# Layer 1 of a packed graph kernel: where the transposed row one-hots come from, and where in a step the edge sum stands

**Profile.** The page is one execution under the profiler, slowest core; times in us unless marked ns, Lnnn a source line. Parts: engine busy times, 40 slices in busy tenths (PEclk is TensorE's granted clock), DMA queues, the critical chain, the costliest instruction groups (busy, mean ns, idle before and its releaser), DMA issues. The chain is left out here.

```text
span 1419.5 us, 29612 instructions
## 1 busy us (share of the span) xinstructions
PE 1281.0 (90%) x9841; PEld 1117.5 (79%) x9900; DVE 1143.7 (81%) x2230; ACT 925.9 (65%) x2476; POOL 374.7 (26%) x708
## 2 busy tenths in 40 slices
PE   7982989899999999999999885999999999999867
PEld 6872666788888888888888774888888888888767
DVE  4874879688897978888888643899899898989867
ACT  5762767555566565556655213888888888888746
POOL 2002436233343434434333000001000110001076
PEclk9995999999999999999999998999999999999979
DMA  4310777999989998989999775977777777877244
GB/s 137 91 36 6 288 295 276 339 330 339 332 322 344 339 336 328 341 328 336 333 337 333 266 265 185 384 277 270 274 278 273 278 274 275 275 266 273 69 118 121
DMA packets 141200, 374.91 MB, mean 264 GB/s; under 512 B 15988, under 2 KB 74996, under 8 KB 141044
## 3 DMA queue, kind: packets, MB, share of 16 engines
q1 hardware_dynamic: 141044, 372.95, 73.2%
HBM read 236.26 MB, written 136.64 MB: 263 GB/s over the span
## 5 line engine op out<-in xcount | busy, mean ns | idle before, releaser
L777 POOL CAST b_put_b<-b_hi 128x8 fp32r<-128x8 f32 x64 | 87.5, 1367 | 373.0 <-ACT b_grs L976 341.7
L1234 PE MATMUL wide<-W2c,c_h 128*128 128x128 f32 x1280 | 173.9, 275 | 2.9
L1234 PEld LDWEIGHTS wide<-W2c,c_h 128*128 128x128 f32 x1280 | 170.1, 193 | 3.3
L839 PEld LDWEIGHTS bank<-b_wt,b_SITl 128*128 128x128 f32 x1280 | 156.4, 190 | 17.9 <-DVE b_wt L1054 13.7
L839 PE MATMUL bank<-b_wt,b_SITl 128*128 128x136 f32 x1280 | 160.1, 280 | 11.3 <-DVE b_wt L1054 11.3
L1054 DVE TENSOR_TENSOR b_wt<-bank,b_aT 128x512 f32<-128x512 f32 (+1 forms) x192 | 103.6, 594 | 79.9 <-PE bank L864 79.9
L1205 POOL TENSOR_SCALAR c_bb<-bet,deg 128x128 f32<-128x128 f32 x64 | 50.5, 806 | 412.1 <-DVE c_res L1424 412.1
L1001 DVE SCALAR_TENSOR_TENSOR b_rl<-duo,b_rh 128x512 fp32r<-128x512 f32 (+1 forms) x192 | 114.2, 599 | 41.8 <-ACT b_rh L922 40.7
L1364 DVE TENSOR_REDUCE c_var<-c_ysq 128x4 f32<-128x512 f32 (+1 forms) x192 | 113.4, 591 | 42.0 <-ACT c_ysq L1293 41.8
L922 ACT ACTIVATE b_rh<-duo 128x512 fp32r<-128x512 f32 (+1 forms) x192 | 101.2, 527 | 38.9 <-PE duo L546 35.5
L1286 ACT ACTIVATE c_h<-bank,b1c 128x512 f32<-128x512 f32 (+1 forms) x192 | 118.9, 619 | 10.5 <-PE bank L1224 7.1
(11 more groups left out here) (244 smaller groups left out, 3325.8 us busy)
## 6 DMA issues: line engine op xcount, KB each, us to landing
si_d<-b_SI SPq DMA_DIRECT2D x64, 640.0 KB, 3.3
sj_d<-b_SJ SPq DMA_DIRECT2D x64, 640.0 KB, 4.7
sit_d<-b_SIT SPq DMA_DIRECT2D x64, 640.0 KB, 4.4
b_SJl<-sj_d SPq DMA_DIRECT2D x64, 640.0 KB, 5.5
b_SITl<-sit_d SPq DMA_DIRECT2D x64, 640.0 KB, 6.3
c_SJ<-sj_d SPq DMA_DIRECT2D x64, 640.0 KB, 5.1
c_SI<-si_d SPq DMA_DIRECT2D x64, 640.0 KB, 6.4
c_SIT<-sit_d SPq DMA_DIRECT2D x64, 640.0 KB, 4.0
```

What stands on the lines that cost most here:

```text
L839: d = pe.matmul(ring[1][:, 0:W], SITl[:, ob, j, :], wt[:, ob, j, :], start=(j == 0), stop=(j == TILES - 1))
L1234: d = pe.matmul(bY[k][:, a:a + P], h[:, k, a:a + P], e.W2c[:, :], start=False, stop=(j == last))
```

**Timings so far.**

| what | value |
|---|---|
| time, median of 3 (lowest to highest) | 1421.6 us (1419.33 to 1424.59) |
| the profiled execution: its own time, its span | 1421.24 us, 1419.5 us |
| TensorE, VectorE, ScalarE, GpSimd busy, share of the span | 90%, 81%, 65%, 26% |
| 500 to 800 us (layer 1): TensorE, VectorE, ScalarE busy of 300 us | 286.07, 250.72, 173.11 us |
| same stretch: granted TensorE clock, DMA share, GB/s | 1.00, 0.90, 330 |
| first and last weighting (L1054) | 257.1 and 864.9 us |
| one compare of SJ (L513), one weighting (L1054), one `bend` (L1001), 512 wide or 256 | 591, 594, 599 ns mean |
| one scan of the softmax (L1012, half of a graph group) | 1503 ns mean |
| batch of four graphs (L1061, L1063, L1067, L1073, L551, L553) | 343, 692, 692, 678, 675, 692 ns |

**Task.**

```python
def _L1_gnn_ref(h, adj_mat, W_l, W_r, w_attn):      # h 64x128x128, adj 64x128x128, 8 heads of 16
    g_l = (h @ W_l.T).reshape(b, n, H, F)
    g_r = (h @ W_r.T).reshape(b, n, H, F)
    g_sum = g_r[:, :, None, :, :] + g_l[:, None, :, :, :]
    e = jnp.einsum('bijhf,f->bijh', jax.nn.leaky_relu(g_sum, SLOPE), w_attn)
    e = jnp.where(adj_mat[..., None] == 0, -jnp.inf, e)
    a = jax.nn.softmax(e, axis=2)
    attn_res = jnp.einsum('bijh,bjhf->bihf', a, g_r)
    return jax.nn.leaky_relu(attn_res.reshape(b, n, H * F), SLOPE)
```

**Patch.**

- SIT is no longer made from SI by ten TensorE transposes and three ScalarE copies at the end of a step, nor loaded back for layer 1. VectorE makes it at the step in which the graph is weighted, with one compare of `number1` with a row number for each edge (`rowno`, made once in steps 4 and 6), between the weighting and `bend(2)`. It is still stored, three steps later than the rest, for layer 2.
- The edge sum moves from behind the first two gathers of the next step to the end of the step that weights the graph, in the place of the transposes.
- The numbering of columns takes the banks in the order 1, 2, 0; the copy of the edge sum's result leads ScalarE's step; a load's buffer is free after the gathering for the weights, no longer after the edge sum.
- SI is made as |number - middle| <= half: ScalarE's pass becomes an Abs (`away`, still bf16), and VectorE's pass a `tensor_scalar` with one comparison.

```diff
-    v.scalar_tensor_tensor(s.SI[:, pos % 4, :], e.number1[:, :], e.end[:, bass.ds(n, 1)], s.after[:, :],
-                           ALU.is_le, ALU.min).then_inc(s.si_ok, 1)
+    v.tensor_scalar(s.SI[:, pos % 4, :], s.away[:, :], e.half[:, bass.ds(n, 1)], None, ALU.is_le).then_inc(s.si_ok, 1)
...
 @block.sync
-                        sp.wait_ge(s.sit_ok, 3 * n - 6)
-                        sp.dma_start(e.sit_v[:, m, :].rearrange("p (j i) -> p j i", i=P),
-                                     s.SIT[:, b, :, :]).then_inc(sit_out[b], 16)
                     m = n - LAG - 2
...
-                            sp.wait_ge(o_mm, m - 1)
+                            sp.wait_ge(g_mm, 3 * m - 3)
...
-                        sp.dma_start(SITl[:, b, :, :], e.sit_v[:, m, :].rearrange("p (j i) -> p j i", i=P)).then_inc(sit_in[b], 16)
+                    m = n - LAG - 3
+                    if 0 <= m < B:
+                        if m >= 3:
+                            sp.wait_ge(sit_out[m % 3], 16 * (m // 3))
+                        sp.wait_ge(sit_ok, m + 1)
+                        sp.dma_start(e.sit_v[:, m, :].rearrange("p (j i) -> p j i", i=P),
+                                     s.SIT[:, m % 3, :, :]).then_inc(sit_out[m % 3], 16)
...
 @block.tensor
                     if A:
                         gather(1)
-                    if O:
-                        pe.wait_ge(w_ok, 3 * o + 3)
-                        pe.wait_ge(wa_ok, o + 1)
-                        pe.wait_ge(sit_in[ob], 16 * (o // 2 + 1))
-                        if A:
-                            pe.wait_ge(s.sit_ok, 3 * n + 1)
-                        for j in range(TILES):
-                            d = pe.matmul(ring[1][:, 0:W], SITl[:, ob, j, :], wt[:, ob, j, :],
-                                          start=(j == 0), stop=(j == TILES - 1))
-                        d.then_inc(o_mm, 1)
...
                             if S:
-                                pe.wait_ge(w_ok, 3 * m + k + 1)
-                            number_columns(pe, s, ring[k], pos + 1, k)
+                                pe.wait_ge(w_ok, 3 * m + (k + 1) % 3 + 1)
+                            number_columns(pe, s, ring[(k + 1) % 3], pos + 1, k)
...
                     if A:
                         score(2)
-                    if N:
-                        pe.wait_ge(s.sj_ok, 3 * g + 2)
-                        transpose_rows(pe, e, s, ring[1], pos + 1, 0)
-                        pe.wait_ge(s.sj_ok, 3 * g + 3)
-                        transpose_rows(pe, e, s, ring[2], pos + 1, 1)
-                        transpose_rows(pe, e, s, ring[0], pos + 1, 2)
+                    if S:
+                        pe.wait_ge(w_ok, 3 * m + 3)
+                        pe.wait_ge(wa_ok, m + 1)
+                        pe.wait_ge(sit_ok, m + 1)
+                        if N:
+                            pe.wait_ge(s.sj_ok, 3 * g + 1)
+                        for j in range(TILES):
+                            d = pe.matmul(ring[1][:, 0:W], s.SIT[:, m % 3, j, :], wt[:, mb, j, :],
+                                          start=(j == 0), stop=(j == TILES - 1))
+                        d.then_inc(o_mm, 1)
...
 @block.vector, behind the weighting and ahead of bend(2)
+                    if S:
+                        if m == 0:
+                            v.wait_ge(rowno_ok, 2)
+                        if m >= 3:
+                            v.wait_ge(sit_out[m % 3], 16 * (m // 3))
+                        v.tensor_tensor(s.SIT[:, m % 3, :, :], e.number1[:, 0:P].unsqueeze(1).broadcast_to([P, TILES, P]),
+                                        rowno[:, :, m:m + 1].broadcast_to([P, TILES, P]), ALU.is_equal).then_inc(sit_ok, 1)
```

More of the change, by code:

```diff
@@ L409, in _ @@
                 q.add(v.tensor_copy(e.first[:, :], bank[:, 0:B]))
-                q.add(v.tensor_scalar(e.unfirst[:, :], bank[:, 0:B], -1.0, None, ALU.mult))
+                q.add(v.tensor_scalar(e.unmid[:, :], e.deg[:, :], -0.5, -0.5, ALU.mult, ALU.add))
                 q.add(v.tensor_reduce(worst[:, 0:1], bank[:, P:P + B], AX.X, ALU.max))
@@ L413, in _ @@
                 q.wait()
-                q.add(v.tensor_tensor(e.end[:, :], e.first[:, :], e.deg[:, :], ALU.add))
+                q.add(v.tensor_scalar(e.half[:, :], e.deg[:, :], 0.5, -0.25, ALU.mult, ALU.add))
                 q.add(v.tensor_scalar(worst[:, 0:1], worst[:, 0:1], float(ECAP), None, ALU.is_gt))
@@ L419, in _ @@
                 q.add(v.tensor_tensor(e.general[:, :], worst[:, 0:1], worst[:, 1:2], ALU.max))
+                q.add(v.tensor_tensor(e.unmid[:, :], e.unmid[:, :], e.first[:, :], ALU.subtract))
                 q.wait()
@@ L484, in start_rows @@
         act.wait_ge(s.si_ok, n)
-    act.activation(s.after[:, :], e.number1[:, :], ACT.Relu, bias=e.unfirst[:, bass.ds(n, 1)]).then_inc(s.after_ok, 1)
+    act.activation(s.away[:, :], e.number1[:, :], ACT.Abs, bias=e.unmid[:, bass.ds(n, 1)]).then_inc(s.after_ok, 1)
 def select_rows(v, e, s, K, pos, late):
@@ L512, in number_edges @@
         v.wait_ge(s.c_mm, 3 * n + k + 1)
-        v.tensor_tensor(s.SJ[:, pos % s.slots, chunk(k)], ring[k][:, 0:width(k)], e.number1[:, chunk(k)],
+        v.tensor_tensor(s.SJ[:, pos % s.slots, chunk(k)], ring[(k + 1) % 3][:, 0:width(k)], e.number1[:, chunk(k)],
                         ALU.is_equal).then_inc(s.sj_ok, 1)
@@ L523, in upper @@
     return words.bitcast(BF16)[:, 1::2]
[L526 to L537, removed]
 def gather_pairs(pe, s, bank, pos, k):
@@ L588, in layer1_packed @@
         s.C = sb("C", [P, 2, P], F32R)
-        s.after = sb("after", [P, ECAP], BF16)
+        s.away = sb("away", [P, ECAP], BF16)
         s.SI = sb("SI", [P, 4, ECAP], F32R)
@@ L592, in layer1_packed @@
         s.SJ = sb("SJ", [P, 4, ECAP], F32R)
-        s.row_slots = 2
-        s.SIT = sb("SIT", [P, 2, TILES, P])
+        s.SIT = sb("SIT", [P, 3, TILES, P])
+        rowno = sb("rowno", [P, TILES, B])
         SJl = sb("SJl", [P, 2, ECAP])
-        SITl = sb("SITl", [P, 2, TILES, P])
         s.xT = sb("xT", [P, P])
@@ L625, in layer1_packed @@
         s.sj_ok = sem("sj_ok")
-        s.s_mm = sem("s_mm")
-        s.sit_ok = sem("sit_ok")
+        sit_ok = sem("sit_ok")
+        ends_in = sem("ends_in")
+        rows_ok = sem("rows_ok")
+        rows_mm = sem("rows_mm")
+        rowno_ok = sem("rowno_ok")
         s.xT_mm = sem("xT_mm")
@@ L637, in layer1_packed @@
         sj_out = [sem(f"sj_out{b}") for b in range(2)]
-        sit_out = [sem(f"sit_out{b}") for b in range(2)]
+        sit_out = [sem(f"sit_out{b}") for b in range(3)]
         seq_g = sem("seq_g")
@@ L642, in layer1_packed @@
         sj_in = [sem(f"sj_in{b}") for b in range(2)]
-        sit_in = [sem(f"sit_in{b}") for b in range(2)]
         gr_in = [sem(f"gr_in{b}") for b in range(2)]
@@ L719, in step @@
                                          spots[:, k, :, :]).then_inc(spots_out, 16)
+                    if n == 3:
+                        sp.wait_ge(spots_out, 32)
+                        sp.dma_start(es[:, :], e.mark_v).then_inc(ends_in, 16)
                     if pos == 1 and 1 <= K <= B // R:
@@ L737, in step @@
                             sp.wait_ge(sj_out[b], 16 * (4 * K + (pos - 3) // 2))
-                            sp.wait_ge(sit_out[b], 16 * (4 * K + (pos - 3) // 2))
                             sp.wait_ge(gr_out[b], 16 * (4 * K + (pos - 3) // 2))
@@ L750, in step @@
                         if inner or m >= 2:
-                            sp.wait_ge(o_mm, m - 1)
+                            sp.wait_ge(g_mm, 3 * m - 3)
                         sp.wait_ge(sj_out[b], r)
                         sp.wait_ge(gr_out[b], r)
-                        sp.wait_ge(sit_out[b], r)
                         sp.dma_start(SJl[:, b, :], e.sj_v[:, m, :]).then_inc(sj_in[b], 16)
                         sp.dma_start(grl[:, b, :, :], e.gr_v[:, m, :].rearrange("p (c f) -> p c f", f=P)).then_inc(gr_in[b], 16)
-                        sp.dma_start(SITl[:, b, :, :], e.sit_v[:, m, :].rearrange("p (j i) -> p j i", i=P)).then_inc(sit_in[b], 16)
-                every_step(sp, step, LAG + 2)
+                    m = n - LAG - 3
[5 more added lines that the diff above has]
+                                     s.SIT[:, m % 3, :, :]).then_inc(sit_out[m % 3], 16)
+                every_step(sp, step, LAG + 3)
                 for b in range(2):
                     sp.wait_ge(si_out[b], 16 * (B // 2))
+                for b in range(3):
+                    sp.wait_ge(sit_out[b], 16 * ((B - 1 - b) // 3 + 1))
             @block.gpsimd
@@ L796, in transpose_exponentials @@
                         o = pe.transpose(bank[:, H * j:H * j + H], top[:, a:a + P], e.ident[0:H, 0:H])
-                    o.then_inc(at_mm, 1)
+                    return o
                 def step(K, pos, inner):
@@ L801, in step @@
                     g, m, o = n + 1, n - LAG, n - LAG - 1
-                    mb, ob = (pos - LAG) % 2, (pos - LAG - 1) % 2
+                    mb = (pos - LAG) % 2
```

(49 more changed lines are left out.)

**Effect.** The edit cost 6.8% of the run time.

The changed kernel takes 1519.2 us (median of 4, 1514.51 to 1519.91) against 1420.8 us (median of 4) of the kernel before: a ratio of 1.068, 95% interval 1.0665 to 1.0695. It is slower, by 98 us, where 1486 us (1446 to 1512) had been forecast.

What follows compares the result with a forecast made beforehand. TensorE was taken to bound layer 1 before, busy 286 of 300 us; with a longer VectorE chain, plus 55 and 14 us gave 1421.6 + 69 = 1490 us, taken as 1486, range 1446 to 1512.

Steps and rivals of the forecast that it cites:

- A step becomes one chain, of about 11.8 us: Layer 1 step: gather, bends, weighting, SIT, bend(2), first SJ compare, edge sum 9.9 us, plus softmax and batch; 1.1 us more.
- In some 50 steps plus 55 us: Layer 1, some 50 steps: each takes 1.1 us more than before because of the longer chain, plus 55 us.
- In the last fourteen steps plus 1.0 us each, 14 us: End of layer 1: the edge sum, which waited for the weighting, now waits for SIT too, plus 14 us.
- The first fourteen steps change by little: Start of layer 1: the first fourteen steps were claimed to change by little; no size was given.
- TensorE bounds the step before; by its work alone it could fall to 9.5 us, and at best the kernel ends at 1396 us: Layer 1: TensorE bounds the 10.7 us step; faster case, VectorE's passes overlap more, step 9.9 us; chance of faster 0.12.
- The faster SI compare falls where VectorE waits: VectorE's step in layer 1: the faster SI compare falls where VectorE waits for the gather; no size was given.
- The DMA engines don't hold the step: Layer 1 step: one of five large transfers leaves the DMA engines, which were claimed not to hold the step.

**Why the prediction was wrong in size and right in direction.**

**The main cause.** VectorE now makes SIT with one compare of 1.475 us in the middle of its step, between the weighting and bend(2), and everything that ends the step stands behind it: bend(2), the first SJ compare, the edge sum, the next gather. With that compare alone moved to the end of VectorE's step, nothing left out, the kernel took 1428.1 instead of 1519.2 us, 91 of the 98 us.

**What failed.** The forecast added 69 us to 1421.6; the kernel took 98 us more. Two terms of the sum were too small: 55 us for the steps in which a graph enters, which measured 71 us, in part because TensorE's clock was taken as full, and 14 us for the last fourteen steps, which measured 24.

- *A step becomes one chain, of about 11.8 us.* Right in mechanism: the compare was priced 1.47 us from a row of like size and took 1.475. At the full clock eight steps take 96.1 us, 12.0 each, against 86.1, 10.76 each, before. The forecast of plus 1.1 us was 0.15 short; in one step of the trace, bend(2) and the first SJ compare, priced at 0.9 us, took 1.16 up to the start of the edge sum. The edge sum lies on the chain as forecast, but its place is a small part of the cost: put back, with TensorE's wait filled so that the clock stayed up, eight steps took 93.8 instead of 96.1 us, 0.3 us each.
- *In some 50 steps plus 55 us.* Mis-sized: 49 steps took 71.1 us more, and the 47 whole ones among them 70.0. At the full clock these 47 would have taken (96.1 - 86.1) / 8 x 47 = 59 us more, an estimate; the other 11 us were not in the sum. They lie where TensorE's clock was low, which the forecast took as full because it had been 1.00 in this part of the kernel before. In the changed kernel TensorE waits up to 1.9 us for bend(2), and the clock was 0.96 from 500 to 800 us. Between 600 and 760 us it was 1.00 and eight steps took 96.1 us; between 497 and 600 us it was 0.85 to 0.97 and they took 103.3. The timeline of one such place:

```profile
567.92 0.39 PE L807 MATMUL wide<-b_rh,put_w 128*128 128x256 f32 x1 [1.53 <-DVE b_rl L987]
568.14 0.28 PE L808 MATMUL wide<-b_rl,put_w 128*128 128x256 f32 x1
568.61 4.22 PE L888 MATMUL bank<-b_wt,b_SIT 128*128 128x136 f32 x20 [0.19 <-DVE b_SJ L513]
```

  A wait of 1.53 us, two short matmuls, and an edge sum of 4.22 instead of 2.56 us, right on the chain: this step took 13.2 us, the same one of other groups of eight 11.5 us. That a low clock costs tens of microseconds in such a pipeline was shown with the edge sum put back: 1523.6 us, and 1495.7 us once idle TensorE time was filled with unused matmuls. In the changed kernel itself no fill was tried, so its 11 us are read from step times and clock alone. By the Trainium skill, TensorE: Matmul & The Clock Gate, section "What's actually happening", a monitor of how busy the array has been sets its clock to 1.2 or 2.4 GHz; the trace agrees in that the clock fell in a kernel whose TensorE waits more: 0.96 granted with 255 of 300 us busy, 1.00 with 286.
- *In the last fourteen steps plus 1.0 us each, 14 us.* Mis-sized: 23.8 us. SIT's whole 1.47 us appears in each (6.53 us instead of 5.06), some 20 us in all; the forecast gave no reason for taking less than SIT's length, and nothing hides it: the edge sum waits 2.29 us instead of 0.81. The rest lies in the step in which the pipeline changes over and in edge sums of 4.1 to 4.2 us at the lower clock.
- *The first fourteen steps change by little.* Right: the first weighting starts 4.4 us later (261.6 instead of 257.1 us), the first copy of an edge sum 2.4 us.
- *TensorE bounds the step before; by its work alone it could fall to 9.5 us, and at best the kernel ends at 1396 us.* Wrong as a bound. With SIT at the end of VectorE's step and the edge sum in its old place, TensorE is rid of the transposes, yet the kernel took 1422.5 us and eight steps 86.4 us against 86.1: TensorE waits 1.1 us a step for VectorE's `lo` instead, the low part of the next graph's projections. A busy share of 95% had hidden that the gather could start only when VectorE had finished SJ and `lo` (in the kernel before, `lo` ends at 609.04 us and the gather starts at 609.09), while the transposes filled most of that wait. Even with the compare and the edge sum in their best places tried here, the change brought no gain.
- *The faster SI compare falls where VectorE waits.* Right: alone, in the kernel before, it took VectorE's pass from 1541 to 879 ns, 64 times 0.66 us, and the kernel only from 1420.5 to 1417.9 us. By the Trainium skill, VectorE: DVE Perf Modes, section "The perf-mode tier table", `tensor_scalar` from SBUF can run at more than one element a cycle where `tensor_tensor` in fp32 can't; the trace agrees, with 875 ns against SIT's 1475 ns for 1280 elements.
- *The DMA engines don't hold the step.* Right: their share fell from 0.90 to 0.66 and no time came of it.

**What to carry to other kernels.**

Work moved to an engine with spare time is priced by where it stands in that engine's order: the same 1.475 us cost 91 us more in the middle of the step than at its end, where the engine waited anyway. When a busy engine is relieved, ask what it would wait for next; if its work only filled a wait for another engine, nothing is won. And where a change makes TensorE wait inside every step, price the steps at the lower clock too, above all what stands on the chain right behind the wait.

**What the runs showed of the hardware.**

TensorE's granted clock fell again and again in steps with a wait of 1.4 to 2.3 us (1.37 us with the edge sum put back, 1.53 and 2.29 us in the changed kernel), though the engine was busy for 85% of the stretch from 500 to 800 us; it did not fall from 320 to 860 us in the kernel before, where the longest wait is 0.9 us. An edge sum that ran whole at the lower level took 4.1 to 4.2 us instead of 2.56. The clock did not fall behind every such wait: of two neighbouring edge sums at the end of layer 1, both behind 2.29 us, one was slow, and with both SIT's compare and the edge sum moved, TensorE waited up to 1.4 us in the steps from 500 to 780 us at a clock of 1.00.

GpSimd's cast of 128x8 elements (L777) took 1388 ns on average beside VectorE's two-input pass for SI and 700 ns beside the one-input `tensor_scalar`; in the steps read in the timelines it ended within 0.1 us of VectorE's pass. Nothing hung on it here; what couples the two was not tried.
